# Reordering the last blocks and the second normalisation of a decoder layer

### What is the reference?

```python
x = x + attn(layernorm(x))          # a chunked state-space block (SSD), x is [4, 512, 512]
x = x + xattn(layernorm(x), fside, ctx)
x = x + ffn(layernorm(x))

# attn: proj = h @ in_proj_w.T; gate, xBC, dt = split(proj)
#   xBC = silu(conv(xBC)); y = ssd(x * dt, dt * A, B, C) + D * x
#   hg = y * silu(gate); y = hg * rsqrt(mean(hg * hg) + EPS) * norm_w
#   return y @ out_proj_w.T
# xattn: a = silu(gate) * up, (gate, up) = split(int8_linear(x, fside)); return int8_linear(a, ctx)
#   int8_linear scales columns by amax(x) over all tokens and amax(w), quantises x and w by row, multiplies
# ffn: 8 experts of width 1024, top-p weights by a softmax router
#   out = sum_e (silu(x @ gate_w[e].T) * (x @ up_w[e].T)) @ down_w[e].T * w[:, e]
```

### Which lines change?

The output projection is dealt out anew: part of it moves behind the placed products of turns 6 and 7, a part of tile 2 goes to turn 8, and the mean square's products (`ssq`) come ahead of the rest. The gate projection of the last block moves to the front of turn 6. The load of `wTr` goes behind the placed transfers of turn 7, with `wnat` close behind it, and that of `w2nat` behind piece 9. ScalarE takes the silu of the convolved block before the square of the gated one. VectorE normalises the first pair of tiles while the later tiles are still being projected, and takes expert pieces 0 to 3 only; GpSimd takes 4 to 11, and 7 to 11 once the third normalisation is done. The two quantised linears' order changes a little: all products of the first come ahead of the transposes of its gated result. Left out below is that VectorE picks this core's half of the residual (`acc`) at another place.

```diff
...
         dnl = (row_tiles(ht[:, DN:2 * DN]), row_tiles(wout[:, DN:]))
-        slots = [units[b][:, i * PW:(i + 1) * PW] for b in (1, 2, 0) for i in range(2)]
+        slots = [units[b][:, i * PW:(i + 1) * PW] for b in (2, 0, 1) for i in range(2)]
...
         def stage(m):
-            return early[m % 2] if m < 4 else eb[m - 4] if m < SLOTS else slots[m % SLOTS]
+            return early[m % 2] if m < 4 else slots[m % SLOTS]
...
                     weights(1)
-                    sp.wait_ge(pjx, NX + 2)
-                    sp.wait_ge(pjg, NX)
-                    sp.dma_start(wTr, guwT).then_inc(ld_wT, 16)
-                    sp.dma_start(w2nat, dnw).then_inc(ld_w2nat, 16)
...
                                      ).then_inc(placed[u % 3], 16)
-                if i == 7:
-                    for m in (2, 3):
-                        weights(m)
-                    for m in (4, 5):
-                        for u in (2 * m + 4, 2 * m + 5):
-                            sp.wait_ge(placed[u % 3], 64 * (u // 3 + 1))
-                        weights(m)
-                    sp.wait_ge(und, NX)
-                    sp.wait_ge(lnd, NX)
-                    sp.dma_start(w2Tr, dnwT).then_inc(ld_w2T, 16)
-            for m in (6, 7, 8, 9):
-                sp.wait_ge(ind, 2 * NX - 3 + m // 2 - 2)
+            sp.wait_ge(pjx, NX + 2)
+            sp.wait_ge(pjg, NX)
+            sp.dma_start(wTr, guwT).then_inc(ld_wT, 16)
+            weights(2)
+            weights(3)
+            for u in (2 * NX - 2, 2 * NX - 1):
+                sp.wait_ge(placed[u % 3], 64 * (u // 3 + 1))
+            sp.dma_start(wnat, guw).then_inc(ld_wnat, 16)
+            sp.wait_ge(und, NX)
+            sp.wait_ge(lnd, NX)
+            sp.dma_start(w2Tr, dnwT).then_inc(ld_w2T, 16)
+            for m in (4, 5, 6, 7, 8, 9):
+                sp.wait_ge(ind, 2 * NX + m // 2 - 4)
                 weights(m)
-            for m in (4, 5):
-                sp.wait_ge(*low_of(m))
-            sp.dma_start(wnat, guw).then_inc(ld_wnat, 16)
-            sp.wait_ge(ind, 2 * NX)
+            sp.dma_start(w2nat, dnw).then_inc(ld_w2nat, 16)
...
-            for m in range(6, PIECES):
+            for m in range(4, PIECES):
                 pool.wait_ge(w_low_first, m)
+                if m == 4:
+                    pool.wait_ge(sbp, 1)
+                if m == 5:
+                    pool.wait_ge(wsr, 1)
                 if m == 6:
-                    pool.wait_ge(sbp, 1)
+                    pool.wait_ge(sbp, 2 * KD + 1)
                 if m == 7:
-                    pool.wait_ge(wsr, 1)
-                if m == 8:
-                    pool.wait_ge(qm, 1)
-                if m == 9:
-                    pool.wait_ge(qm, 3)
-                if m == 10:
-                    pool.wait_ge(sbp, 2 * KD + 1)
-                if m == 11:
...
                 if m >= 5:
-                    act.wait_ge(yd, m - 4)
+                    act.wait_ge(yrd, m - 4)
...
+            def gate_silu(q):
+                act.wait_ge(pjg, q + 1)
+                nc.scalar.activation(gs[:, q % 3], ps[:, 1, :], ACT.Silu).then_inc(gsd, 1)
...
                     nc.scalar.activation(eb[n % 2], eb[n % 2], ACT.Exp, scale=-1.0).then_inc(ed, 1)
+                if i == 6:
+                    gate_silu(n)
...
                     conv_in(c + 2)
+                    conv_out(c + 2)
...
                                          scale=nw[:, n:n + 1]).then_inc(wout_high, 1)
-                if c < NX:
-                    conv_out(c + 2)
-                if 0 <= n < NX:
-                    act.wait_ge(pjg, n + 1)
-                    nc.scalar.activation(gs[:, n % 3], ps[:, 1, :], ACT.Silu).then_inc(gsd, 1)
-                if i >= 6:
-                    weight_high(2 * (i - 6))
-                    weight_high(2 * (i - 6) + 1)
+                if 0 <= n < NX - 1:
+                    gate_silu(n)
+                if i == 6:
+                    weight_high(0)
+                    weight_high(1)
+            nc.scalar.activation(spare[:], ones, ACT.Ln)
+            weight_high(2)
+            weight_high(3)
             root(slice(0, TT), 2)
+            weight_high(4)
+            root(slice(0, TH), 3)
+            weight_high(5)
+            root(slice(TH, TT), 4)
...
             weight_high(7)
-            root(slice(0, TH), 3)
-            weight_high(8)
-            root(slice(TH, TT), 4)
-            weight_high(9)
...
                     nc.scalar.activation(spare[:], ones, ACT.Silu)
-                    weight_high(10)
-                    weight_high(11)
+                    weight_high(8)
+                    weight_high(9)
...
+            weight_high(10)
+            weight_high(11)
...
             nc.vector.tensor_copy(g64, g[0:CHUNK, :, CHUNK:]).then_inc(gmr, 1)
+            def first_low(m):
+                dve.wait_ge(w_high, m + 1)
+                nc.vector.tensor_tensor(place(gul, dnl, 0, m), stage(m), place(guh, dnh, 0, m),
+                                        ALU.subtract).then_inc(w_low_first, 1)
...
                     win_split(4)
-                if i >= 6:
-                    for m in (2 * i - 12, 2 * i - 11):
-                        dve.wait_ge(w_high, m + 1)
-                        nc.vector.tensor_tensor(place(gul, dnl, 0, m), stage(m), place(guh, dnh, 0, m),
-                                                ALU.subtract).then_inc(w_low_first, 1)
-            for lin in range(2):
+                if i == 7:
+                    first_low(0)
+                    first_low(1)
+            def weight_rows(lin):
...
                 nc.vector.reciprocal(a, a).then_inc(awr_done, 1)
-                if lin == 0:
-                    dve.wait_ge(ssq, 1)
-                    root_of(ps[:, 7, 0:TT], slice(0, TT), 1.0 / DIN)
+            weight_rows(0)
+            first_low(2)
+            dve.wait_ge(ssq, 1)
+            root_of(ps[:, 7, 0:TT], slice(0, TT), 1.0 / DIN)
+            first_low(3)
...
             dve.wait_ge(ld_res, 16)
-            for a in range(2):
-                pair = range(2 * a, 2 * a + 2)
-                for tt in pair:
-                    ins = residual(tt)
+            def spread_of(tt):
+                return nc.vector.bn_stats(st6[:, tt, :], xc[:, tt, :])
+            def root_of_pair(tt):
+                for t in (tt, tt + 1):
+                    ins = nc.vector.bn_aggr(mv[:, t, :], st6[:, t, :])
                 link(ins)
-                moments(xc, pair)
-                if a:
-                    for tt in range(2):
-                        largest_z(tt)
-                refined(rn, slice(2 * a, 2 * a + 2), 3 + a)
-                for tt in pair:
-                    nc.vector.tensor_scalar(zn[:, tt, :], xc[:, tt, :], mv[:, tt, 0:1], rn[:, tt:tt + 1],
-                                            ALU.subtract, ALU.mult).then_inc(zr, 1)
-            for tt in (2, 3):
-                largest_z(tt)
+                root_of(mv[:, tt:tt + 2, 1], slice(tt, tt + 2))
+            def normalized(tt):
+                nc.vector.tensor_scalar(zn[:, tt, :], xc[:, tt, :], mv[:, tt, 0:1], rn[:, tt:tt + 1],
+                                        ALU.subtract, ALU.mult).then_inc(zr, 1)
+            residual(0)
+            link(residual(1))
+            spread_of(0)
+            link(spread_of(1))
+            root_of_pair(0)
+            third = own.mark(residual(2))
+            refined(rn, slice(0, TH), 3)
+            normalized(0)
+            normalized(1)
+            fourth = own.mark(residual(3))
+            own.wait(third)
+            spread_of(2)
+            own.wait(fourth)
+            link(spread_of(3))
+            root_of_pair(2)
+            largest_z(0)
+            largest_z(1)
+            refined(rn, slice(TH, TT), 4)
+            normalized(2)
+            normalized(3)
+            weight_rows(1)
+            largest_z(2)
+            largest_z(3)
...
                 if i == 6:
-                    out_proj(0, range(5))
-                if i == 7:
-                    out_proj(0, (5,))
-                    out_proj(1, range(6))
+                    gate(n)
...
                     out_proj(1, (6,))
-                    out_proj(2, range(7))
-                    pe.wait_ge(wd, NX)
-                    out_proj(3, range(7))
+                    out_proj(2, range(4))
...
                     ins.then_inc(fsd, 1)
+                if i == 7:
+                    out_proj(1, range(2))
...
                         ins.then_inc(ind, 1)
-                if 0 <= n < NX:
+                if i == 6:
+                    out_proj(0, range(6))
+                if i == 7:
+                    out_proj(1, range(2, 6))
+                if 0 <= n < NX - 1:
...
-            for tt in range(TT):
-                out_proj(tt, (NX - 1,)).then_inc(op, 1)
...
             ins.then_inc(ssq, 1)
+            out_proj(0, (NX - 1,)).then_inc(op, 1)
+            out_proj(1, (NX - 1,)).then_inc(op, 1)
```

(27 more changed lines are left out.)

### What did one profiled run look like?

One profiled execution on the slowest core, in us unless ns is written; L12 is line 12 of the kernel. 1 busy time (PEld: TensorE's weight loads), 2 busy tenths in 40 slices (PEclk: granted clock), 3 DMA queues, 4 the chain that ended last, 5 costly groups with the idle time before them and its releaser, 6 DMA issues.

```text
span 520.8 us, 9415 instructions; the slowest of 8 cores (514.4 to 520.8 us)
## 1 busy us (share of the span) xinstructions
PE 437.3 (84%) x3278; PEld 306.5 (59%) x3278; DVE 339.0 (65%) x513; ACT 242.8 (47%) x323; POOL 85.9 (16%) x99
## 2 busy tenths in 40 slices
PE   0686999899996942565389999999999999999997
PEld 0454665566563522423178578585876858678583
DVE  2772668898884677887637848668484875748332
ACT  0465755455553422454156646456363653636220
POOL 5235444455530000331100000000000000000000
PEclk9997799999998875675589999999999999999999
DMA  6936646353366950221014866847477484763001
GB/s 164 301 86 146 149 124 157 81 174 88 93 151 186 323 181 0 81 78 45 1 42 133 270 204 182 297 109 253 141 236 241 132 274 137 234 197 123 2 0 42
DMA packets 59775, 76.23 MB, mean 146 GB/s; under 512 B 6544, under 2 KB 43920, under 8 KB 59344
## 3 DMA queue, kind: packets, MB, share of 16 engines
q1 hardware_dynamic: 58576, 75.51, 48.7%
q10 hardware_dynamic: 1152, 0.12, 0.2%
HBM read 70.50 MB, written 0.92 MB: 137 GB/s over the span
## 4 chain that ended last, share of the span: by engine, by line
PE 68%; DVE 12%; ACT 7%; issue 7%; DMA 3%; SPq 1%; POOL 1%; DVEq 0%; ACTq 0%; POOLq 0%
PE ps L1263 19%; PE ps L1265 18%; PE ps L1264 18%; PE ps L1419 4%; DMA dtb_bc<-in_dt_bias 2%; DMA room<-decays 1%; PE ps L1406 1%; PE ps L1403 1%; PE ps L1491 1%; DVE cacc L891 1%; DVE workb L986 1%; DVE st L852 1%; DVE wsc L1099 1%; PE ps L1393 1%; ACT L696 1%
## 5 line engine op out<-in xcount | busy, mean ns | idle before, releaser
L1263 PE MATMUL ps<-bT,win 128*128 128x256 bf16 x256 | 70.5, 275 | 1.7 <-DVE cT L1191 1.7
L1263 PE MATMUL ps<-bT,worka 128*128 128x256 bf16 x256 | 69.8, 273 | 1.5 <-DVE gs L1243 1.5
L1264 PE MATMUL ps<-cT,win 128*128 128x256 bf16 x256 | 70.5, 275 | 0.0
L1265 PE MATMUL ps<-bT,win 128*128 128x256 bf16 x256 | 70.4, 275 | 0.0
L1265 PE MATMUL ps<-bT,workb 128*128 128x256 bf16 x256 | 69.8, 273 | 0.0
L1264 PE MATMUL ps<-cT,worka 128*128 128x256 bf16 x256 | 69.8, 273 | 0.0
L1243 DVE TENSOR_TENSOR gs<-cacc,ps 128x512 f32<-128x512 f32 x32 | 21.8, 682 | 60.5 <-ACT cacc L824 60.5
L824 ACT ACTIVATE cacc<-ps 128x512 f32<-128x512 f32 x32 | 18.8, 588 | 67.3 <-PE ps L1265 67.3
L816 ACT ACTIVATE xn<-gs 128x512 bf16<-128x512 f32 x32 | 20.2, 631 | 58.2 <-DVE gs L1243 58.2
L1246 DVE TENSOR_TENSOR spread_c<-gs,xn 128x512 bf16<-128x512 f32 x32 | 22.2, 693 | 26.8 <-ACT xn L816 26.8
L1226 DVE TENSOR_TENSOR workb<-room,worka 128x1024 bf16<-128x1024 f32 x32 | 37.4, 1221 | 2.7 <-ACT worka L661 2.5
(11 more groups left out here) (272 smaller groups left out, 976.0 us busy)
## 6 DMA issues: line engine op xcount, KB each, us to landing
room<-in_downT SPq DMA_DIRECT2D x32, 512.0 KB, 5.7
room<-in_gateT SPq DMA_DIRECT2D x29, 512.0 KB, 4.3
room<-in_upT SPq DMA_DIRECT2D x29, 512.0 KB, 5.1
room<-in_winT SPq DMA_DIRECT2D x4, 1024.0 KB, 18.7
spread_c<-cums SPq DMA_DIRECT2D x16, 256.0 KB, 4.8
room<-decays SPq DMA_DIRECT2D x64, 64.0 KB, 2.4
et<-spread SPq DMA_DIRECT2D x8, 448.0 KB
wst<-in_woutT SPq DMA_DIRECT2D x8, 256.0 KB, 6.8
```

Source lines behind the costliest of these rows:

```text
L1263: nc.tensor.matmul(dst, wh, mh, start=first, stop=False)
L1264: nc.tensor.matmul(dst, wh, ml, start=False, stop=False)
L1265: return nc.tensor.matmul(dst, wl, mh, start=False, stop=last)
```

### How fast was the old version?

| what | value |
|---|---|
| time, median of three runs | 523.15 us |
| the profiled execution's own time | 522.34 us |
| its span, slowest core | 520.8 us |
| spans of the eight cores | 514.4 to 520.8 us |
| TensorE busy, of the span | 437.3 us (84%) |
| VectorE busy | 339.0 us (65%) |
| ScalarE busy | 242.8 us (47%) |
| GpSimd busy | 85.9 us (16%) |
| one 128x512 bf16 product in the chain of waits | 0.22 us |
| first product of the experts, in the chain of waits | starts at 261.95 us |

### What was predicted before the run?

It took TensorE, with gaps, to bound the blocks and a serial VectorE and ScalarE chain the second normalisation. 4.5 + 8 + 2 + 1 - 1 = 14.5 us took 523.15 to 508.7 us, 502 to 516 in 8 of 10 cases.

### What happened to the run time?

Faster: a run takes 3.7% less time than it did.

The changed kernel takes 503.87 us (median; 503.54 to 504.26), against 523.15 us for the kernel before. The ratio is 0.9632, with a 95% interval of 0.9614 to 0.9649: 19.3 us, or 3.7%, less. The profiled execution took 503.54 us with a span of 502.0 us; the eight cores' spans are 497.0 to 502.0 us.

The account below looks back on a forecast made before the run.

Parts of the forecast that it names:

- the normalisation hidden under the projection: Second normalisation: with some 42 products (9 us) behind the mean square, its root and first pair of tiles are hidden; 8 us gained.
- the quantised part: Fourth term, the quantised part: it loses GpSimd's pieces beside it and some waits; 1 us gained.
- the placed transfers: Last placed transfers: with the wTr load behind them they land before TensorE asks; 4.5 of 4.8 us idle taken back.
- The early silu: In the blocks: the early silu fills part of the 2.3 us per 25 that TensorE idles; 2 us gained.
- The charge for five GpSimd pieces behind the third normalisation: After the third normalisation: five GpSimd pieces, 10.7 us, covered by TensorE's first three expert groups; 1 us charged against the gain.
- The way feared: ScalarE's high parts ahead of the roots wait on DMA, late GpSimd pieces hold back expert 1's loads: 527 us; slower 0.05.

### Why was the prediction right, and where its sizes were off?

The change was forecast to take the kernel from 523.15 to 508.7 us, between 502 and 516; it measured 503.87 us. The direction was right, and so was the largest term, the normalisation hidden under the projection. The forecast gain of 14.5 us was too small by 4.8 us, and the term that missed most is the fourth, the quantised part (1 us said, 3.9 measured). The term of the placed transfers came out near its size in part by luck, as its idle time had two causes and only one was named.

**The main cause.** In the kernel before, the mean square, its root and the normalisation came behind all of the output projection on TensorE: the root could start at 188.2 us on the slowest core, and the last tile was normalised at 204.4. In the changed kernel 42 of the projection's products, 9 us of TensorE's time, run beside that chain. With the mean square's products put back behind them and nothing else changed, the median span of cores 4 to 7 went from 498.3 to 509.0 us. That is 10.7 us, of which the trace shows 9 where the products stand: about half of the gain of 19.3 us. But that order works only with the rest of the change: given to the kernel before alone, it brought a ratio of 0.9987 (0.9966 to 1.0009), as TensorE then stood 7.39 us waiting for the last block's squares on the slowest core, and the mean square waited on VectorE behind expert splits and row maxima. Which part of the rest it needs most (VectorE's two expert splits and a row maximum moved away, or the projection's products moved behind the placed ones) was not run separately.

**The placed transfers (said: 4.5 us back, by getting them out ahead of the `wTr` load).** Right that they were late, and near in size, but the prediction put all of TensorE's 4.8 us of idle time down to them. They now go out at 150.17 and not 160.50 us, and TensorE waits 0.17 us for them. On the slowest core before, TensorE waited 1.94 us for the transfers (0.3 to 1.9 on the eight cores) and, just ahead of that, 2.82 us for VectorE on every core. VectorE had stood 5.41 us for ScalarE's high parts of two expert pieces, which ScalarE made only behind the silu of the last gate product. The change moved that gate product to the front of turn 6 and the splits to turn 7, and this wait went too; it did not return when the gate product and the loads were put back and the splits were left in turn 7. As the transfers landed last, both had to go for the whole gain; by these waits, moving the loads alone would have given some 0.3 to 1.9 us (an estimate, not run). From turn 6's transposes to the end of the placed products it took 27.2 us before and 20.8 now; 12 products of 0.22 us (2.6 us) were moved out of that stretch, so 3.8 us of idle time went. With the loads and the last gate product put back together, the median span of cores 4 to 7 grew by 8.3 us and TensorE waited 4.78 us for the transfers. That is more than the term, since TensorE then also stood 1.8 and 0.8 us for VectorE where the changed kernel runs the gate product, and the projection's 12 products no longer fill part of the wait for the transfers.

**The mean square and the normalisation (said: 8 us, from 42 products run beside them).** Right in mechanism, a little small: 9 us by the trace, 10.7 us by the run. The picture of the root and first pair being hidden and the rest left over was loose, though. The chain from the mean square to the last normalised pair kept its length, 16.2 us before and 15.4 us after; it starts 9 us earlier with respect to TensorE's work. The 0.8 us were lost again by the first product of the quantised part (20.5 us from the normalised pair before, 21.3 after). The prediction's 15.2 us in series end at the third tile, at 203.41 us; the last one starts at 203.87.

**The early silu (said: 2 us).** Right in mechanism, and about right in size. TensorE's wait for the silu, 0.9 to 2.8 us on the eight cores before, is gone on all of them, and turn 6 starts 2.2 us earlier in the median (140.5 to 145.1 us before, 139.6 to 142.3 now). With the silu back behind the square the median span of cores 4 to 7 grew by 2.0 us; turn 6 started 1.3 us later there.

**The quantised part (said: 1 us).** This is the mis-sized term. The stretch from the first linear's first product to the second linear's first broadcast went from 14.9 to 11.0 us (medians of eight cores), 3.9 us. With two GpSimd pieces put back beside it, 1.8 us of that came back, and with TensorE's order put back, no more than 0.2 us. The remaining 2 us I put down to VectorE, which picked this core's half of the residual there and now does so in the second linear, with no more time spent there (22.3 us from its first broadcast to the experts' first product, 22.4 before). In the kernel before, VectorE's timeline and below it GpSimd's in this stretch show both causes:

```profile
225.52 0.74 DVE L1155 TENSOR_SCALAR xs<-spread_c,which 128x1024 f32<-128x1024 f32 x1
226.88 0.75 DVE L1146 SCALAR_TENSOR_TENSOR workb<-ps,xsc,worka 128x512 f32<-128x512 f32 x1 [0.62 <-PE ps L1491]
...
228.77 0.89 DVE L1163 SCALAR_TENSOR_TENSOR xs<-spread_c,which,xs 128x512 f32<-128x512 f32 x1
229.58 2.33 DVE L1166 TENSOR_TENSOR worka<-workb 128x256 f32<-128x256 f32 x1
...
232.69 0.74 DVE L1163 SCALAR_TENSOR_TENSOR xs<-spread_c,which,xs 128x512 f32<-128x512 f32 x1
233.35 0.42 DVE L1166 TENSOR_TENSOR worka<-workb 128x256 f32<-128x256 f32 x1
```

```profile
229.38 2.26 POOL L631 TENSOR_TENSOR room<-room 128x1024 bf16<-128x1024 f32 x1 [0.27 <-POOL room L631]
```

The residual's first instruction cost nothing, as VectorE idled 0.62 us behind it for TensorE. The other two held back what follows by 0.8 and 0.7 us, 1.5 us in all; this is read from the trace and was not run by itself, and some 0.5 us stay unexplained. The multiplication of line 1166 takes 2.33 us beside a piece and 0.42 us without one, and the prediction could have priced that from this trace. The Trainium skill, "SBUF — State Buffer", section "SBUF: two separate sides", says that a VectorE instruction with two inputs in SBUF contends with a GpSimd instruction that reads SBUF, and that the pair of ports they share is an exclusive lock held for the whole instruction. The traces agree: in the three cases shown, this one and two with the pieces put back, VectorE's multiplication ends 0.27 to 0.29 us behind the end of the piece, and an operation with one input in PSUM keeps its 0.75 us.

**The charge for five GpSimd pieces behind the third normalisation (said: 1 us).** It did not come. From the experts' first product to the end it is 259.0 us both before and after, medians of eight cores. The sum of what the stages gave (silu, idle time ahead of the last placed products, mean square, quantised part), 2.2 + 3.8 + 9 + 3.9 us, is 18.9 us; the measured gain is 19.3. The undone parts add up to more (8.3 + 10.7 + 2.0 + 3.2 = 24.2 us), so they are not independent, and their costs are not to be added.

The way feared, that ScalarE's high parts ahead of the roots wait for loads, did not come: on the slowest core ScalarE had the first root done at 173.57, 0.6 us after VectorE gave its input at 172.97. The wait for an expert piece's load is in the chain, but ahead of the mean square.

### What carries over to other kernels?

Where a reduction over everything gates a serial chain on other engines, hold back some of the long engine's work that does not feed the reduction and run it beside the chain; but first clear the queues of the engines that must compute and use the reduction, as moving the one without the other gave nothing here. Ahead of a small transfer that an engine waits for, put no wait on a late event in the same queue. Before pricing a stretch of idle time, list who ended each wait in it: here one total of 4.8 us was two waits with two causes. Do not run GpSimd's reads of SBUF beside short VectorE instructions with two SBUF inputs on the critical path: look for one instruction of a group with a much longer time than its fellows.

### What did the runs show of the hardware?

A 512 KB load whose issue stands at 145.61 us, just ahead of eight placed transfers, was waited for until 157.79 us, 12.1 us, where such loads land in a median of 4.9 us (`in_upT` into `room`, over the whole run). On the eight cores of the changed kernel this load took 9.0 to 12.1 us. In the kernel before, where the placed transfers went out only after it had landed, it took 7.9 to 9.9 us, so the transfers behind it explain at most a part. ScalarE's cast and VectorE's split of that piece then lay on the path to the mean square. It is a path that opened only because the others were shortened. Whether that load can be moved off it was not tried.
